# First attention of a two-layer decoder: pass 0 issued ahead of the scan's preparation, scans spread 0, 4, 5, 5, 5, 5, 5, 3 over the passes, more buffers, slot sums in PSUM

**Trace summary.** How to read it: one execution, slowest core, us unless ns; L and a number is a source line. 1 busy time by engine, 2 the same in 40 slices (tenths; PEclk the granted TensorE clock), 3 DMA queues, 4 the chain that set the end, 5 groups by cost and what they waited for, 6 DMA issues and landing times.

```text
span 1020.6 us, 16098 instructions
## 1 busy us (share of the span) xinstructions
PE 892.4 (87%) x5267; PEld 578.8 (57%) x5271; DVE 761.5 (75%) x1362; ACT 508.5 (50%) x1004; POOL 422.4 (41%) x338
## 2 busy tenths in 40 slices
PE   7789999999999999979888999899826885899886
PEld 2446565656666666656776767577613573343443
DVE  6669797878787878879583555566467787998897
ACT  3554545344544445445344333345523337798585
POOL 1244738292837464554204433233277332121013
PEclk9789999999999999998799999899957797899998
DMA  5811111112121121100715999899743100000001
GB/s 183 276 61 67 62 57 70 58 51 77 51 65 64 62 67 62 62 1 2 206 64 178 293 297 308 262 282 290 201 129 93 52 1 1 7 6 8 2 6 37
DMA packets 53840, 105.08 MB, mean 103 GB/s; under 512 B 8569, under 2 KB 26305, under 8 KB 53281
## 3 DMA queue, kind: packets, MB, share of 16 engines
q1 hardware_dynamic: 48033, 88.76, 27.1%
q0 software_dynamic: 5760, 15.74, 6.2%
HBM read 87.34 MB, written 17.14 MB: 102 GB/s over the span
## 4 chain that ended last, share of the span: by engine, by line
PE 44%; DVE 26%; DMA 8%; issue 8%; POOL 5%; ACT 5%; SPq 2%; DVEq 0%; POOLq 0%; ACTq 0%
PE ps L721 5%; PE ps L895 4%; PE ps L806 4%; PE ps L686 4%; DMA y_dram<-y_out 3%; DVE row_max L2586 3%; DMA w_dn<-in_w_dn 3%; PE ps L907 3%; PE ps L1227 2%; POOL key_part L1455 2%; PE ps L676 2%; DVE state L2042 2%; PE ps L1213 2%; PE ps L734 2%; DVE on L2115 2%
## 5 line engine op out<-in xcount | busy, mean ns | idle before, releaser
L1376 POOL TENSOR_TENSOR state<-state,c_row 128x1024 f32<-128x1024 f32 x32 | 77.4, 2418 | 181.3 <-DVE state L2042 98.7
L1427 POOL DMA_INDIRECT xg<-x_dram,tok_of x68 | 65.4, 962 | 145.6 <-PE ps L953 103.6
L721 PE MATMUL ps<-w_vg,xT 128*128 128x512 f32 x256 | 118.1, 605 | 8.0 <-DVE th L2066 8.0
L895 PE MATMUL ps<-w_gv,xgT 128*128 128x352 f32 (+1 forms) x272 | 89.5, 473 | 1.3 <-DVE y_out L2363 1.3
L1369 POOL TENSOR_TENSOR drive<-du,b_row 128x1024 f32<-128x1024 f32 x32 | 90.3, 2822 | 0.2
L2053 DVE TENSOR_TENSOR aT<-ps,tri 128x768 f32<-128x768 f32 x64 | 59.9, 955 | 34.2 <-PE ps L686 33.8
L676 PE MATMUL ps<-xT,w_qks 128*128 128x512 f32 x192 | 84.9, 592 | 0.0
L2042 DVE TENSOR_TENSOR_SCAN state<-decay,drive 128x1024 f32<-128x1024 f32 x32 | 83.9, 2623 | 0.0
L2586 DVE TENSOR_REDUCE row_max<-ps 128x4 f32<-128x1024 f32 x64 | 74.5, 1217 | 8.2 <-PE ps L1192 7.4
L721 PEld LDWEIGHTS ps<-w_vg,xT 128*128 128x128 f32 x256 | 47.1, 194 | 56.6 <-issue 45.1
L1379 POOL TENSOR_TENSOR y<-y,state 128x1024 f32<-128x1024 f32 x32 | 75.4, 2356 | 2.5
(11 more groups left out here) (317 smaller groups left out, 2005.7 us busy)
## 6 DMA issues: line engine op xcount, KB each, us to landing
w_gv<-in_w_gv SPq DMA_DIRECT2D x68, 352.0 KB
w_dn<-in_w_dn SPq DMA_DIRECT2D x68, 176.0 KB
y_dram<-y_out SPq DMA_DIRECT2D x68, 128.0 KB, 7.4
b_row<-x_dbl_dram SPq DMA_DIRECT2D x16, 512.0 KB, 3.6
c_row<-x_dbl_dram SPq DMA_DIRECT2D x16, 512.0 KB, 4.7
y_dram<-blank SPq DMA_DIRECT2D x4, 1408.0 KB, 13.4
w_vg<-in_wvg SPq DMA_DIRECT2D x8, 512.0 KB, 3.3
w_qks<-in_wqks SPq DMA_DIRECT2D x8, 384.0 KB, 3.1
```

What stands on the lines that cost most here:

```text
L721: last = mm(bank(PJ + t % 2), xT[:, k, t * P:(t + 1) * P], w_vg[:, k, :], start=(k == 0), stop=(k == KD - 1))
L895: last = mm(ps[:, j, 0:2 * F], x_of(k), w(k), start=(k == 0), stop=(k == KD - 1))
L1376: G.tensor_tensor(state[:, n % 2], state[:, n % 2], c_row[:, j], ALU.mult).then_inc(read_out, 1)
```

**Old kernel.**

| what | value |
|---|---|
| time, median of 3 runs | 1028.4 us (1027.19 to 1035.44) |
| the profiled execution | 1022.43 us, span 1020.6 us |
| PE busy over the span | 892.4 us (87%) |
| DVE, ACT, POOL busy over the span | 761.5, 508.5, 422.4 us |
| in 0 to 60 us: PE, DVE, POOL busy | 43.16, 40.31, 18.79 us, granted clock 0.86 |
| in 250 to 300 us: PE, DVE, POOL busy | 49.14, 40.05, 30.05 us, granted clock 1.00 |
| GpSimd, mean of one: drive, product with `c_row`, sum into `y` | 2822, 2418, 2356 ns |

**Reference program.**

```python
# first attention, for each head (q, k: 64; v, gate: 128; slots: 64)
s = clip(x @ Ws, -32, 32)
z = cumlogsumexp(s over time); p = exp(s - z); g = exp(z_prev - z)
hk = hk * g + k p^T;  ok = q . hk          # each time step
pv = softmax(ok)
hv = hv * g + p v^T;  ov = pv . hv         # each time step
o = ov * rsqrt(mean(ov**2) + 1e-5) * g_norm_weight
x = layernorm(x + (o * silu(x @ Wg)) @ Wo)

# selective scan of ctx_1024 (256 channels, 16 states); z is the normed x
u = silu(conv4(in_proj_w @ ctx) + conv_b)
dt_lo, Bm, Cm = x_proj_w @ u
delta = softplus(dt_proj_w @ dt_lo + dt_proj_b);  A = -exp(A_log)
state = state * exp(delta * A) + (delta * u) * Bm       # each time step
y = (state . Cm + D * u) * silu(z)
x = layernorm(x + y)
```

**Change tried.**

- Pass 0 starts when its slots are clipped and exponentiated. The preparation's `x_pad`, `conv`, `aux`, `aux2` and `x_dbl` move to tiles that pass 0 does not write (or not yet). The row projection comes behind value tile 1 of pass 0, the step size behind tiles 2 and 4, softplus behind the reads, its last sums at the start of pass 1. `log_sums(0)` and the sums of the slots move into pass 0 too.
- Pass 0 carries no scan; the others carry 4, 5, 5, 5, 5, 5 and 3, in five places of a pass ("front" ahead of gate 0, "masks" and "masks2" behind the reads, "gated" and "clip" behind the gating).
- Three state buffers (one is half of `u`), five drive buffers (one is the other half of `u`), four buffers of squares, rows of B and C loaded apart as each falls free.
- The sums of the slots' exponentials and their squared multiple of epsilon lie in PSUM from pass 1 on; one operation on them becomes two.
- The loops over the passes are written out.

The diff, cut to its core:

```diff
+STATE_UNITS = DS * ET
+LEADS = 5
+SLOTS = ("front", "masks", "masks2", "gated", "clip")
+SCANS = ((), SLOTS[1:]) + (SLOTS,) * 5 + (("front", "gated", "clip"),)
+STATES = 3
+SCAN_AT = {at_slot: n for n, at_slot in enumerate((i, slot) for i in range(PAIRS) for slot in SCANS[i])}
...
-        drive = sb("drive", [P, 2, TOK])
+        drive = sb("drive", [P, LEADS - 1, TOK])
         state = sb("state", [P, 2, TOK])
...
-        conv = v[:].rearrange("p a b -> p (a b)").rearrange("p (e n) -> p e n", e=ET)
-        aux = th[:].rearrange("p a b -> p (a b)").rearrange("p (e n) -> p e n", e=ET)
-        aux2 = on[:].rearrange("p a b -> p (a b)").rearrange("p (e n) -> p e n", e=ET)
+        def state_of(m):
+            return state[:, m % STATES] if m % STATES < 2 else u[:, 1]
+        def drive_buf(m):
+            return drive[:, m % LEADS] if m % LEADS < LEADS - 1 else u[:, 0]
+        def sq_of(b):
+            return sq[:, b] if b < 2 else sT[:].rearrange("p (k r n) -> p k r n", k=2, r=4)[:, b - 2]
...
+        def early_reads(i):
+            return units_at((i - 1, "gated"), (i - 1, "clip"), (i, "front"))
+        def early_drives(i):
+            return units_at((i, "masks"), (i, "masks2"), (i, "gated"), (i, "clip"))
+        conv = state[:]
+        x_dbl = wT[0:XD]
+        aux = drive[:, 0:ET]
+        aux2 = drive[:, ET:2 * ET]
...
 # TensorE, step(i)
                 project_vg(0)
+                if i == 0:
+                    scores(0, range(2, 3))
                 project_vg(1)
+                if i == 0:
+                    scores(0, range(3, 4))
+                    inner_rows()
...
                 project_vg(2)
+                if i == 0:
+                    step_size(0)
                 project_vg(3)
...
                 for t in range(4, TILES - 1):
                     project_vg(t)
+                    if i == 0 and t == 4:
+                        step_size(1)
...
 # TensorE, ahead of the passes
             project_qks(0, True, range(6))
-            pe.wait_ge(scan_consts, 96)
-            pe.wait_ge(u_ready, 2)
-            for half in range(2):
...
-            scores(0, range(1, B), AB)
-            pe.wait_ge(scan_act, 10)
-            with pe.Fori(0, PAIRS - 1) as i:
-                step(i, False)
-            step(PAIRS - 1, True)
+            pe.wait_ge(inner_copied, 4)
+            scores(0, range(2))
+            for i in range(PAIRS):
+                step(i, i == PAIRS - 1)
...
 # GpSimd
             for e in range(ET):
                 pool.wait_ge(softplus_step, 4 + 2 * e)
                 G.tensor_tensor(du[:, e], delta[:, e], u[:, e], ALU.mult).then_inc(pool_set, 1)
...
+            for i in range(1, PAIRS):
+                read_and_drive(early_reads(i), early_drives(i), (0, *units_at((i, "front"))))
+                read_and_drive(units_at((i, "masks")), units_at((i + 1, "front")), (0, *units_at((i, "masks2"))))
+                if i < PAIRS - 1:
+                    pool.wait_ge(zT_ready, i + 2)
+                read_and_drive(units_at((i, "masks2")), [], (0, 0))
+            read_and_drive(early_reads(PAIRS), [], (0, 0))
...
 # ScalarE, step(i)
-                decay_of(i, 0)
+                if i > 1:
+                    decay_at(i, "masks")
                 for t in range(2):
                     values_and_gate(t)
...
+                if i == 0:
+                    copy_inner_rows()
+                    log_sums(0)
+                values_and_gate(2)
+                if i == 0:
+                    softplus_parts(0)
+                values_and_gate(3)
+                values_and_gate(4)
...
 # VectorE, step(i)
+                if i == 1:
+                    add_logs(0)
+                    add_logs(1)
+                scan_at(i, "front")
                 gate(0)
                 gate(1)
-                scan(i, 0)
+                if i == 0:
+                    all_sums()
+                sums = slot_sum[:] if i == 0 else ps[:, AB, 384:384 + 2 * TILES]
+                eps = eps_sq[:] if i == 0 else ps[:, AB, 384 + 2 * TILES:384 + 4 * TILES]
...
-                V.tensor_reduce(slot_sum[:], slot_exp[:], AX.X, ALU.add).then_inc(vec_step, 1)
+                V.tensor_reduce(sums, slot_exp[:], AX.X, ALU.add).then_inc(vec_step, 1)
                 gate(5)
...
-                V.scalar_tensor_tensor(out=eps_sq[:], in0=slot_sum[:], scalar=LN_EPS, in1=slot_sum[:], op0=ALU.mult,
-                                       op1=ALU.mult).then_inc(vec_step, 1)
+                V.tensor_scalar(sum_eps[:], sums, LN_EPS, None, ALU.mult).then_inc(vec_step, 1)
                 gate(6)
+                dve.wait_ge(vec_step, at(i, CHAIN, 3))
+                V.tensor_tensor(eps, sum_eps[:], sums, ALU.mult).then_inc(vec_step, 1)
...
-                scan(i, 1)
+                if i == 0:
+                    exp_plus_one()
+                scan_at(i, "masks")
+                scan_at(i, "masks2")
                 for b in range(B):
                     dve.wait_ge(squares_ready, at(i, 4, b + 1))
-                    V.tensor_reduce(ss[:, 4 * b:4 * b + 4], sq[:, b % 2], AX.X, ALU.add).then_inc(squares_read, 1)
+                    V.tensor_reduce(ss[:, 4 * b:4 * b + 4], sq_of(b), AX.X, ALU.add).then_inc(squares_read, 1)
...
-                V.scalar_tensor_tensor(out=ss[:], in0=ss[:], scalar=1.0 / DV, in1=eps_sq[:], op0=ALU.mult,
+                V.scalar_tensor_tensor(out=ss[:], in0=ss[:], scalar=1.0 / DV, in1=eps, op0=ALU.mult,
                                        op1=ALU.add).then_inc(squares_read, 1)
...
 # VectorE, ahead of the passes
+            taps(0, range(DC))
+            taps(1, range(DC - 1))
+            clip_slots(0)
+            taps(1, range(DC - 1, DC))
+            dve.wait_ge(const_loaded, 48)
+            mask_scores(0, range(2))
             gated_conv(0)
+            mask_scores(0, range(2, 3))
             gated_conv(1)
-            clip_slots(0)
-            dve.wait_ge(eT_ready, 2)
...
+            mask_scores(0, range(3, B))
```

More of the change, by code:

```diff
@@ L418, in build @@
         softplus_step = sem("softplus_step")
-        a_ready = sem("a_ready")
-        bc_loaded = [sem(f"bc_loaded{j}") for j in range(2)]
-        a_picked = sem("a_picked")
+        b_loaded = [sem(f"b_loaded{j}") for j in range(2)]
+        c_loaded = [sem(f"c_loaded{j}") for j in range(2)]
         decay_ready = sem("decay_ready")
@@ L541, in _, with load_b, load_c @@
             sp.wait_ge(x_dbl_copied, 2)
-            sp.dma_start(x_dbl_dram, x_dbl[:]).then_inc(x_dbl_stored, 16)
+            sp.dma_start(x_dbl_dram, x_dbl).then_inc(x_dbl_stored, 16)
             sp.wait_ge(x_dbl_stored, 16)
[L545 to L552, removed]
+            def load_b(n):
+                src = x_dbl_dram[DR + n:DR + n + 1, :].to_broadcast([P, TOK])
+                sp.dma_start(b_row[:, n % 2, :], src).then_inc(b_loaded[n % 2], 16)
+            def load_c(n):
+                src = x_dbl_dram[DR + DS + n:DR + DS + n + 1, :].to_broadcast([P, TOK])
+                sp.dma_start(c_row[:, n % 2, :], src).then_inc(c_loaded[n % 2], 16)
+            for n in range(2):
+                load_b(n)
+                load_c(n)
             sp.wait_ge(pool_set, 2)
@@ L560, in _, with rows_behind @@
                              blank[:].unsqueeze(1).to_broadcast([P, free // P, D])).then_inc(y_blank, 16)
-            def loads(i, last):
+            def rows_behind(reads, drives):
+                for k in range(max(len(reads), len(drives))):
+                    for m in reads[k:k + 1]:
+                        if m % 2 and m // 2 + 2 < DS:
+                            sp.wait_ge(read_out, m + 1)
+                            load_c(m // 2 + 2)
+                    for m in drives[k:k + 1]:
+                        if m % 2 and m // 2 + 2 < DS:
+                            sp.wait_ge(drive_ready, m + 1)
+                            load_b(m // 2 + 2)
+            for i in range(PAIRS - 1):
+                rows_behind(early_reads(i), early_drives(i))
                 sp.wait_ge(proj_ready, at(i, 14, 14))
[L565 to L568, removed]
+                sp.dma_start(w_vg[:], a["wvg"][i + 1]).then_inc(vg_loaded, 16)
+                rows_behind(units_at((i, "masks")), units_at((i + 1, "front")))
+                if i < PAIRS - 2:
                     sp.wait_ge(proj_ready, at(i, 14, 20))
-                    sp.dma_start(w_qks[:], a["wqks"][bass.ds(i + 2, 1)].rearrange("a p k n -> (a p) k n")).then_inc(qks_loaded, 16)
+                    sp.dma_start(w_qks[:], a["wqks"][i + 2]).then_inc(qks_loaded, 16)
                 sp.wait_ge(mixed_ready, at(i, 4, 4))
[L572 to L578, removed]
+                sp.dma_start(w_o[:], a["wo"][i + 1]).then_inc(wo_loaded, 16)
+                rows_behind(units_at((i, "masks2")), [])
+            rows_behind(early_reads(PAIRS - 1), early_drives(PAIRS - 1))
             sp.wait_ge(proj_ready, 14 * (PAIRS - 1) + 6)
@@ L688, in both_heads, with scores, inner_rows, step_size @@
```

(163 more changed lines are left out.)

66 lines of the change are left out of this document (22 added, 44 removed).

**After the run.** Change in run time: -1.5%.

The median is 1015.17 us (1012.42 to 1019.63, 4 runs) against 1031.54 us before (1027.19 to 1035.44, 4 runs). The ratio is 0.9848, 95% interval 0.9808 to 0.9888: 16.4 us faster. The forecast was 1005 us, between 991 and 1020.

The account below looks back on a forecast made before the run. TensorE, busy 49.14 of 50 us, was taken to bound the passes, with the gain in the serial preparation ahead of them; 1028.4 - 16 (opening) - 3 (six passes) - 4 (last pass) = about 1005 us, range 991 to 1020.

Parts of the forecast that it names:

- The opening: Preparation ahead of the passes: pass 0 starts at about 25 us, takes some 62; pass 1 starts near 87, 16 us saved.
- The places of the scans: Most passes: front scan fills VectorE's 3.88 us wait; second scan, 2.28 us, nearly paid by 2.26 us operation shrinking to 0.3.
- The six passes in the middle: TensorE still sets these passes; an earlier slot product may give back half a microsecond in each of six, 3 us.
- The last pass: Last pass: loses the scan behind its masks and VectorE's wait for the first gate, about 4 us saved.
- The strongest way to a slower kernel: GpSimd and VectorE's scans hold each other up: five passes grow 4.7 us each, about 1039 us; slower by over 1%: 0.07.
- The sum: Whole kernel: 1028.4 - 16 - 3 - 4 = about 1005 us.

**Why the time fell by 16 us and not by 23.**

The main cause is the order of the opening. Before, pass 0 of the first attention began behind most of the scan's preparation, at 38.96 us, and TensorE waited 7.97 us in it for a gate behind softplus and behind the first scan's decay; after, it begins when its slots are exponentiated, at 23.16 us, and the preparation runs between its steps. With the preparation alone put back ahead of pass 0, and scans, buffers and PSUM sums left as after, pass 1 began at 98.25 instead of 85.93 us and the attention ended 11.05 us later, out of 19.87 us that the change gained up to there.

**The opening: right in its size, but most of one wait had another cause.** The prediction started pass 0 at 25 us, gave it 62 us and put pass 1 at 87 us, 16 us sooner than before. It was 23.16, 62.77 and 85.93 us: 17.07 us sooner. In pass 0 TensorE was idle for 2.0 of 62.77 us, against 9.2 of 64.04 before.

The prediction put the 7.97 us before down to a gate that queues behind softplus. The trace before shows softplus done on VectorE at 49.62 us, while TensorE waits from 47.60 to 55.57 us. The last 6 us come by pass 0's own scan: VectorE copies the factors of its decay, ScalarE has by then stood 8.55 us with that decay, and the gate's `tanh` stands behind it.

```profile
46.37 3.25 DVE L2192 TENSOR_TENSOR delta<-delta,v 128x1024 f32<-128x1024 f32 x1
...
49.55 2.30 DVE L2194 COPY a_cur<-a_neg 128x4 f32<-128x4 f32 x1
...
51.96 1.15 ACT L1533 ACTIVATE decay<-delta,a_cur 128x1020 f32<-128x1020 f32 x1 [8.55 <-DVE a_cur L2194]
...
54.68 0.38 ACT L1533 ACTIVATE th<-ps 128x256 f32<-128x256 f32 x1
```

With the preparation ahead of pass 0 but no scan in pass 0, the wait for that gate was 1.99 us, and pass 0 took 59.48 us. So of the 17.07 us, 12.32 belong to the order of the opening; 4.56 were gained in a pass 0 without a scan, which the prediction did not price, and 0.19 in its start. A pass 0 with a scan in the new order was not run.

The wait also cost clock. From 55.57 to 60 us, after 7.97 us in which TensorE did nothing, the mean granted clock was 0.63, most of it at the lower of its two levels (1.2 of 2.4 GHz), and eight matmuls of value tiles took 5.31 us; in pass 4, at 1.00, eight take 3.70 us. In pass 0 after, the granted clock is 1.00.

**The places of the scans: right, but not the whole price.** The front scan was to fill VectorE's idle time ahead of the first gate, and it does (1.68 us idle are left of 3.88 in pass 4). The second scan behind the masks was to be paid by the norm's sum, 2.26 us, shrinking to about 0.3 us; it shrank to 0.17 us, and from the last mask to the first gated row 7.48 us pass instead of 7.63.

**The six passes in the middle: the step that failed.** The prediction took half a microsecond off each of passes 1 to 6, 3 us in all; together they took 319.89 us instead of 319.79. Pass 1 grew by 1.33 us: softplus' last four additions stand at its start, which the prediction counted nowhere, and TensorE waits 1.21 us there for a gate behind them; with these additions ahead of pass 0, pass 1 took 53.34 instead of 54.61 us. Passes 2 to 6 shrank by 0.25 us only. With the earlier slot product the mixing of values comes 0.28 us sooner in pass 4, but nothing of that is left where the output projection starts (41.48 us into the pass, 41.50 before): the fifth scan cost something on ScalarE, an engine the prediction left out. A decay for a scan behind the gating waits there for the buffer that the second scan behind the masks frees, the copy of the next queries waits behind that decay, and TensorE waits 0.88 us for the copy. With that scan left out of these five passes they took 51.99 instead of 53.06 us each, and the wait was gone. With the two decays moved behind the norm the wait was gone too, but a wait of 0.4 us for the gated rows came in its place and the pass shrank by 0.24 us only: two scans in a row hold back the norm as well, whose sum comes 34.23 us into pass 4 there, and 32.04 us into it with one scan.

**The sums in PSUM: what keeps the middle passes from growing.** With them back in SBUF each of passes 2 to 6 took 0.99 us more, 54.05 us, longer than the 53.30 us of four scans before, and the last pass 0.99 us more too; the attention lost 5.94 us. A product of 16 elements then took 1.91 us and ended with GpSimd's operation. With one of the operands in PSUM the same product took 0.17 us while GpSimd was at work, and with both in SBUF it took 0.17 us in pass 0, where GpSimd was idle; so both stand in VectorE's timeline of the kernel after:

```profile
52.72 0.17 DVE L2182 TENSOR_TENSOR eps_sq<-sum_eps,slot_sum 128x16 f32<-128x16 f32 x1
...
264.69 0.17 DVE L2182 TENSOR_TENSOR ps<-sum_eps,ps 128x16 f32<-128x16 f32 x1
```

This agrees with the Trainium skill, page "SBUF — State Buffer", section "SBUF: two separate sides", by which VectorE and GpSimd share a pair of ports as an exclusive lock and a VectorE operation with two inputs from SBUF can wait for a whole GpSimd operation.

**The last pass: right in its reasons, too large.** 4 us were forecast from the missing scan behind the masks and the vanished wait; it gained 2.90. The two decays now stand on ScalarE ahead of the norm's exponential, with nothing to hide them. The chain of waits of the kernel after shows it (start, us, what):

```profile
435.67 2.17 ACT decay L1584 x2
...
437.97 0.23 ACT rstd L1584
438.22 1.22 DVE on L2210 x5
```

With the decays moved behind the norm the last pass took 51.98 instead of 52.99 us, which makes 3.91 us of the 4 that were forecast.

**The strongest way to a slower kernel: it did not come.** GpSimd and VectorE's scans were to hold each other up and lengthen five passes by 4.7 us each. GpSimd is busy for 35.14 of 53.06 us in such a pass, and the fifth scan costs 1.07 us, most of it by the way through ScalarE. Such a hold-up stood in the kernel before, once in each of passes 1 to 7. There the scan behind gates 0 and 1 began during a GpSimd operation and took 3.80 us in pass 4, and GpSimd's next drive took 4.35 instead of 2.36 us:

```profile
268.01 2.37 POOL L1379 TENSOR_TENSOR y<-y,state 128x1024 f32<-128x1024 f32 x1
268.72 3.80 DVE L2042 TENSOR_TENSOR_SCAN state<-decay,drive 128x1024 f32<-128x1024 f32 x1
270.33 4.35 POOL L1369 TENSOR_TENSOR drive<-du,b_row 128x1024 f32<-128x1024 f32 x1
```

After, GpSimd is idle, but for 0.05 us, while the scans of that pass run, and each scan that the timeline of the passes shows singly takes 2.26 to 2.29 us.

**The sum.** 17.07 - 0.10 + 2.90 = 19.87 us where 23 were forecast. Between that and the 16.4 us of the medians lie 3.5 us that the change does not explain: behind the attention the program is the same, that part took between 541.9 and 559.0 us in six profiled executions of kernels that share it, and what sets it in one execution was not tried. The forecast of 1005 us missed the median by 10 us: 3.1 in these stages, these 3.5, and 3.1 because it was counted from a median of 1028.4 us, where the kernel before has 1031.54 us beside the result.

**What to carry to other kernels.**

Work that has to come before some later stage need not come before the first one: look for a pass whose buffers it does not share, and lay it between that pass's steps; here pass 0 began 15.80 us sooner, and 11.05 us of the gain hung on that order. A wait that ends behind one piece of work need not be that work's: here most of it went with the scan that stood in the same pass. When one more operation goes into a full pass, follow its buffers too: here VectorE had room for a scan, and the decay that waited for the scan's buffer stopped copies on ScalarE and through them TensorE. VectorE's small operations on SBUF cost what GpSimd had in flight: the same 16 elements took 0.17 or 1.91 us.

**What the runs showed of the hardware that was not expected.**

A scalar multiplication of 16 elements with one input, from SBUF to SBUF, also waited for GpSimd: 0.61 us, ending at 266.10 us beside GpSimd's 266.06, against 0.17 us with its input in PSUM, and 0.17 us from SBUF in pass 0, where GpSimd was idle. A scan of 128 x 1,024 that began during a GpSimd operation took 3.80 instead of 2.28 us, and the GpSimd operation behind it 4.35 instead of 2.36. The attention's middle passes repeat to 0.03 us in one execution, and pass 0 to 0.02 us across four kernels, while the part behind them, with its gathers and weight streams, spread over 17 us; a change of 5 us in the first half of such a kernel is seen at a border of stages and hardly in four runs of the whole.
